# Two couples of embeddings looked up with one-hot rows, sums over eight steps, and a ring of kernel chunks in a pairwise-product tower

### Which function is being tuned?

```python
e = jnp.stack([tbl_0[ids[:, 0]], tbl_1[ids[:, 1]], ..., tbl_31[ids[:, 31]]], axis=1)
rows, cols = np.triu_indices(32, k=1)
p, q = e[:, rows, :], e[:, cols, :]
pij = jnp.einsum('bpe,dpe,bpd->bp', p, kernel, q)      # kernel: (64, 496, 64)
z = pij @ W.T + b                                      # W: (256, 496)
h = jnp.concatenate([z, dense_ctx], axis=1)
h = jnp.maximum(h @ W_top1 + b_top1, 0.0)
h = jnp.maximum(h @ W_top2 + b_top2, 0.0)
y = h @ W_top3
```

### Which lines change?

The first two couples of the first half are no longer gathered. Their four tables (1,000 to 1,250 rows) are loaded whole, 125 partitions by 8 or 10 rows. VectorE compares the ids with the row numbers of a block to make one-hot rows, 34 blocks in all, and TensorE multiplies the table's block by them, which gives the couple already transposed. GpSimd begins with couple 2, and gathers for the second half once the tables are used. The products are summed over eight steps at a time, with sixteen product buffers in place of eight; the last eight steps of all are summed in two fours. Transposes of the second half, and the last ones of the first half, come in pairs of couples where listed, and behind sums or two steps later. The kernel blocks go through a ring of eight chunks and are loaded twice. The three slots of contractions stay.

```diff
-FIRST_CHUNKS = 4
-CHUNK_LEAD = 12
+CHUNK_SLOTS = 8
+FIRST_CHUNKS = 3
+CHUNK_LEAD = 16
+LOOKED_UP = 2
+LOOKUP_ROWS = (1000, 1000, 1000, 1250)
+LOOKUP_PARTS = 125
+LOOKUP_MAX = max(LOOKUP_ROWS) // LOOKUP_PARTS
+ONEHOT_SLOTS = 8
+LATE_COUPLE = 11
+COUPLE_GROUPS = ([(c, 1) for c in range(LOOKED_UP, 12)] + [(12, 2), (14, 1), (15, 1)],
+                 [(c, 2) for c in range(0, COUPLES, 2)])
 WARM_UPS = 10
 T_SLOTS = 3
-SUM_STEPS = 4
+SUM_STEPS = 8
 SUM_LAG = 2
-PROD_SLOTS = 8
+PROD_SLOTS = 16
 STRIP = 32
 FILL_STEPS = 32
 DENSE_STEP = 58
 MLP_LOADS = 9
+MLP_LOAD_CHUNK = 12
...
+def sum_ends(h):
+    ends = list(range(SUM_STEPS, N_STEPS + 1, SUM_STEPS))
+    return ends if h < HALVES - 1 else ends[:-1] + [N_STEPS - SUM_STEPS // 2, N_STEPS]
+SUMS = [(h, start, end) for h in range(HALVES) for start, end in zip([0] + sum_ends(h), sum_ends(h))]
+def summed_with(step):
+    h, i = divmod(step, N_STEPS)
+    return next(b for b, (g, start, end) in enumerate(SUMS) if g == h and i < end) + 1
...
+    last = HALVES - 1
+    for h, start, end in SUMS:
+        if (h, end) != (last, N_STEPS):
+            due(h * N_STEPS + end - 1 + SUM_LAG, "sums", h, start, end)
+    for h in range(last):
+        end = h * N_STEPS + N_STEPS - 1 + SUM_LAG
+        due(end + 2, "z_early", h)
+        due(end + 2, "z_late", h)
+        due(end + 4, "h1", h, 0)
+        due(end + 6, "h1", h, 1)
+        due(end + 8, "h2", h)
+        due(end + 10, "y", h)
...
+        for c, count in COUPLE_GROUPS[h]:
+            at = h * N_STEPS + first[c] - 1
+            if h > 0 or c >= LATE_COUPLE:
+                at = max(k for k in after if k < at and any(item[0] == "sums" for item in after[k]))
+            if any(item[0] == "couples" for item in after.get(at, [])):
+                at += 2
+            due(at, "couples", h, c, count)
+    plan = [("lookup", 0, c) for c in range(LOOKED_UP)] + after.get(-1, [])
+    for step in range(HALVES * N_STEPS):
+        plan.append(("step",) + divmod(step, N_STEPS))
+        plan += after.get(step, [])
+    plan += [("z_early", last), ("sums",) + SUMS[-1], ("z_late", last), ("h1", last, 0), ("h1", last, 1),
...
-        kw = sb("kw", [P, CHUNKS * CHUNK_COLS])
+        kw = sb("kw", [P, CHUNK_SLOTS * CHUNK_COLS])
+        row_of = sb("row_of", [LOOKUP_PARTS, sum(LOOKUP_ROWS) // LOOKUP_PARTS])
...
+        tbl = [emb[0:LOOKUP_PARTS, HBT + f // 2, f % 2 * LOOKUP_MAX * D:(f % 2 + 1) * LOOKUP_MAX * D]
+               for f in range(2 * LOOKED_UP)]
+        onehot = et[0:LOOKUP_PARTS, COUPLES - ONEHOT_SLOTS:, HB:]
+        ids_all = pij[0:LOOKUP_PARTS, HALVES - 1, :, :].bitcast(I32)
...
+        lookup_order = [x for m in range(LOOKED_UP) for x in lookup_blocks(m)]
...
+            def load_chunk(k):
+                slot = k % CHUNK_SLOTS
+                sp.dma_start(kw[:, slot * CHUNK_COLS:(slot + 1) * CHUNK_COLS],
+                             k_chunks[k % CHUNKS]).then_inc(chunk_loaded[slot], 16)
+            def load_lookup(m):
+                sp.dma_start(ids_all[:, 2 * m:2 * m + 2, :],
+                             ids_t[2 * m:2 * m + 2, :].unsqueeze(0).broadcast_to([LOOKUP_PARTS, 2, HB])
+                             ).then_inc(lookup_ids_loaded[m], 16)
+                for f in (2 * m, 2 * m + 1):
+                    sp.dma_start(tbl[f][:, 0:LOOKUP_ROWS[f] // LOOKUP_PARTS * D],
+                                 tables[f].rearrange("(p c) d -> p (c d)", p=LOOKUP_PARTS)
+                                 ).then_inc(tables_loaded[f], 16)
...
+            sp.dma_start(row_of[:, :], row_numbers).then_inc(row_of_loaded, 16)
+            for m in range(LOOKED_UP):
+                load_lookup(m)
...
+            for k in range(HALVES * CHUNKS):
+                if k >= FIRST_CHUNKS:
+                    sp.wait_ge(t_ready, max(chunk_steps(k)[0] - CHUNK_LEAD, 1))
+                if k >= CHUNK_SLOTS:
+                    sp.wait_ge(t_ready, chunk_steps(k - CHUNK_SLOTS)[1] + 1)
+                load_chunk(k)
+                if k == MLP_LOAD_CHUNK:
+                    for load in mlp_loads:
+                        sp.dma_start(*load).then_inc(mlp_loaded, 16)
...
-                for c in range(COUPLES):
+                if h > 0:
+                    pool.wait_ge(onehot_used, len(lookup_order))
+                for c in range(LOOKED_UP if h == 0 else 0, COUPLES):
...
+                if kind == "lookup":
+                    act.wait_ge(onehot_used, sum(len(lookup_blocks(m)) for m in range(item[2] + 1)))
+                    nc.scalar.activation(et[:, item[2], cols(h)], ps[:, LOOKUP_BANK[item[2]], 0:HB],
+                                         ACT.Copy).then_inc(et_ready, 1)
+                elif kind == "couples":
+                    c, count = item[2:]
+                    act.wait_ge(transposed, COUPLE_USES.index(item) + 1 - LOOKED_UP)
+                    nc.scalar.activation(et[:, c:c + count, cols(h)],
+                                         ps[:, TP, 0:count * HB].rearrange("p (c b) -> p c b", b=HB),
+                                         ACT.Copy).then_inc(et_ready, 1)
...
+            for i, (f, c, row) in enumerate(lookup_order):
+                if i >= ONEHOT_SLOTS:
+                    dve.wait_ge(onehot_used, i - ONEHOT_SLOTS + 1)
+                dve.wait_ge(row_of_loaded, 16)
+                dve.wait_ge(lookup_ids_loaded[f // 2], 16)
+                nc.vector.tensor_scalar(onehot[:, i % ONEHOT_SLOTS, :], ids_all[:, f, :], row_of[:, row:row + 1],
+                                        None, ALU.is_equal).then_inc(onehot_ready, 1)
...
+            def look_up(m):
+                for i, (f, c, row) in enumerate(lookup_order):
+                    if f // 2 == m:
+                        pe.wait_ge(tables_loaded[f], 16)
+                        pe.wait_ge(onehot_ready, i + 1)
+                        half = f % 2 * D
+                        nc.tensor.matmul(ps[half:half + D, LOOKUP_BANK[m], 0:HB], tbl[f][:, c * D:(c + 1) * D],
+                                         onehot[:, i % ONEHOT_SLOTS, :], start=(c == 0),
+                                         stop=(c == LOOKUP_ROWS[f] // LOOKUP_PARTS - 1)).then_inc(onehot_used, 1)
+            def transpose_couples(h, first, count):
+                pe.wait_ge(et_ready, COUPLE_USES.index(("couples", h, first, count)))
+                for c in range(first, first + count):
+                    pe.wait_ge(gathered[h][c], 16 * 2 * HBT)
+                    for b in range(HBT):
+                        to = (c - first) * HBT + b
+                        last = nc.tensor.transpose(ps[:, TP, to * P:(to + 1) * P],
+                                                   emb[:, h * HBT + b, 2 * c * D:2 * (c + 1) * D], ident[:, :])
                 last.then_inc(transposed, 1)
...
+                k = h * CHUNKS + at // 8
+                pe.wait_ge(chunk_loaded[k % CHUNK_SLOTS], 16 * (k // CHUNK_SLOTS + 1))
+                pe.wait_ge(et_ready, max(couple_taken(h, c) for group in groups for c in group))
                 wait_slot("step", h, i)
...
+            def sum_pairs(h, start, end):
+                pe.wait_ge(prod_ready, h * N_STEPS + end)
+                f = start // FILL_STEPS
+                if start % FILL_STEPS == 0 and (h or f):
                     pe.wait_ge(pij_ready, fill_taken(h, f - 1) if f else fill_taken(h - 1, FILLS - 1))
-                for x in range(2 * SUM_STEPS):
-                    s = h * N_STEPS + done + x // 2
-                    at = (within + x // 2) // 2
-                    last = nc.tensor.matmul(ps[STRIP * (x % 4):STRIP * (x % 4 + 1), ACC, :],
-                                            sel[:, STRIP - 2 - 2 * at:2 * STRIP - 2 - 2 * at],
-                                            prod[:, s % PROD_SLOTS, x % 2, :],
-                                            start=(at == 0), stop=(at == FILL_STEPS // 2 - 1))
...
```

More of the change, by code:

```diff
@@ L67 @@
 N_STEPS = len(STEPS)
-SUMS = N_STEPS // SUM_STEPS
 FILLS = N_STEPS // FILL_STEPS
 W_CHUNKS = 2 * FILLS
+def sum_ends(h):
[5 more added lines that the diff above has]
+    return next(b for b, (g, start, end) in enumerate(SUMS) if g == h and i < end) + 1
 def make_plan():
@@ L78, in make_plan @@
             first.setdefault(c, i)
-    plan = []
     after = {}
@@ L83, in due @@
         after.setdefault(step, []).append(item)
-    for h in range(HALVES):
[L86 to L105, removed]
+    last = HALVES - 1
[10 more added lines that the diff above has]
+        due(end + 10, "y", h)
+    for h in range(HALVES):
+        for c, count in COUPLE_GROUPS[h]:
[10 more added lines that the diff above has]
+    plan += [("z_early", last), ("sums",) + SUMS[-1], ("z_late", last), ("h1", last, 0), ("h1", last, 1),
              ("h2", last), ("y", last)]
@@ L111, with couple_taken, lookup_rows @@
 SLOT_USES = [item for item in PLAN if item[0] in ("step", "z_early", "h1", "h2", "y")]
[L112 to L120, removed]
-def fill_taken(h, f):
-    last = FILL_STEPS * (f + 1) // SUM_STEPS - 1
```

(97 more changed lines are left out.)

### Where does the old version spend its time?

One profiled execution on the slowest core, in us unless ns is written; L12 is line 12 of the kernel. 1 busy time (PEld: TensorE's weight loads), 2 busy tenths in 40 slices (PEclk: granted clock), 3 DMA queues, 4 the chain that ended last, 5 costly groups with the idle time before them and its releaser, 6 DMA issues.

```text
span 249.8 us, 4139 instructions
## 1 busy us (share of the span) xinstructions
PE 224.9 (90%) x1732; PEld 140.1 (56%) x1732; DVE 153.3 (61%) x138; ACT 23.1 (9%) x53; POOL 122.2 (49%) x134
## 2 busy tenths in 40 slices
PE   6112969999999999999899999999999999999896
PEld 6001725555556656656348675666566555556484
DVE  0000555777787777878954333777887877877320
ACT  2000100000001000020121302000001000000021
POOL 5777777777777777777777777710000000000000
PEclk9655688999999999999999999999999999999999
DMA  6411133333333333851111111100000000000000
GB/s 224 159 26 26 42 98 111 110 113 111 113 110 112 113 110 113 300 173 29 21 29 26 26 29 26 26 13 0 3 1 3 0 3 0 0 3 0 3 0 0
DMA packets 8371, 15.02 MB, mean 60 GB/s; under 512 B 2977, under 2 KB 3617, under 8 KB 8354
## 3 DMA queue, kind: packets, MB, share of 16 engines
q1 hardware_dynamic: 4258, 10.56, 12.3%
q0 software_dynamic: 4096, 4.20, 8.5%
HBM read 14.75 MB, written 0.00 MB: 59 GB/s over the span
## 4 chain that ended last, share of the span: by engine, by line
PE 84%; POOL 9%; issue 3%; DMA 2%; ACT 1%
PE ps L430 46%; PE ps L445 24%; POOL emb L297 9%; PE ps L413 4%; PE ps L457 3%; PE ps L493 3%; PE ps L501 3%; DMA emb<-in_tbl,ids_sb 1%; DMA ids_sb<-in_ids 1%; PE ps L509 1%; PE ps L490 1%; ACT et L309 0%; ACT pij L313 0%; ACT emb L333 0%; ACT y_sb L337 0%
## 5 line engine op out<-in xcount | busy, mean ns | idle before, releaser
L353 DVE TENSOR_TENSOR prod<-ps,et 128x1024 f32<-128x1024 f32 x128 | 149.1, 1218 | 81.5 <-PE ps L430 81.4
L297 POOL DMA_INDIRECT emb<-in_tbl,ids_sb x128 | 121.5, 949 | 40.1 <-issue 38.7
L430 PE MATMUL ps<-et,kw 64*128 64x256 f32 x1024 | 125.1, 390 | 0.0
L430 PEld LDWEIGHTS ps<-et,kw 64*128 64x128 f32 x1024 | 96.3, 190 | 31.9 <-issue 21.6
L445 PE MATMUL ps<-prod,sel 128*32 128x512 f32 x512 | 63.5, 611 | 0.0
L413 PE MATMUL ps<-ident,emb 128*128 128x128 f32 x64 | 14.8, 315 | 20.3 <-DMA emb<-in_tbl,ids_sb 18.6
L445 PEld LDWEIGHTS ps<-prod,sel 128*32 128x32 f32 x512 | 13.8, 110 | 30.1 <-issue 22.0
L413 PEld LDWEIGHTS ps<-ident,emb 128*128 128x128 f32 x64 | 6.9, 148 | 36.3 <-issue 20.0
L309 ACT ACTIVATE et<-ps 128x256 f32<-128x256 f32 x32 | 12.3, 384 | 154.2 <-PE ps L413 154.2
L457 PE MATMUL ps<-pij,w_sb 128*128 128x256 f32 x32 | 7.7, 388 | 0.8 <-ACT pij L313 0.8
L493 PE MATMUL ps<-emb,w_sb 128*128 128x256 f32 x32 | 8.2, 382 | 0.0
(11 more groups left out here) (21 smaller groups left out, 13.9 us busy)
## 6 DMA issues: line engine op xcount, KB each, us to landing
kw<-in_k_chunks SPq DMA_DIRECT2D x16, 512.0 KB, 3.5
emb<-in_tbl,ids_sb POOLq DMA_INDIRECT x128, 2.4
w_sb<-in_w SPq DMA_DIRECT2D x2, 512.0 KB
w_sb<-in_w_t SPq DMA_DIRECT2D x1, 512.0 KB
w1d_raw<-in_w_dense SPq DMA_DIRECT2D x1, 256.0 KB
dense_raw<-in_dense_t SPq DMA_DIRECT2D x1, 256.0 KB
ids_sb<-in_ids SPq DMA_DIRECT2D x1, 64.0 KB, 1.8
bp_sb<-in_b_pair SPq DMA_DIRECT2D x1, 1.0 KB
```

What stands on the lines that cost most here:

```text
L297: pool.indirect_dma_start(emb[:, bt, f * D:(f + 1) * D], None, tables[f], bass.IndirectOffsetOnAxis(ids_sb[:, f, bt:bt + 1].bitcast(U32), ...
L353: nc.vector.tensor_tensor(prod[:, s % PROD_SLOTS, :, :].rearrange("p j (g b) -> p j g b", b=HB), t.rearrange("p j (g b) -> p j g b", b=HB) ...
L430: last = nc.tensor.matmul(t[:, jj, x * HB:(x + 1) * HB], kw[own, (at + x) * P:(at + x + 1) * P], et[own, right, cols(h)], start=True, stop ...
```

### What were the times without the change?

| | before |
|---|---|
| median of three runs | 252.4 us |
| profiled execution: its own time, and its span | 251.59 us, 249.8 us |
| TensorE matmuls busy | 224.9 us (90%) |
| VectorE busy | 153.3 us (61%) |
| GpSimd busy (issues 128 gathers) | 122.2 us (49%) |
| TensorE's waits for gathers, ahead of transposes | 18.6 us in 5 waits, longest 4.4 us |
| TensorE's waits for ScalarE's copies of transposes | 1.7 us in 3 waits |
| granted TensorE clock, 10 to 20, 20 to 30, 30 to 40, 40 to 60 us | 0.50, 0.55, 0.83, 1.00 of full speed |
| TensorE busy in the same stretches | 1.90, 5.77, 7.86 of 10 us, 20.00 of 20 us |

### Faster or slower?

New time over old: 1.0259, so slower.

The kernel took 258.39 us, the median of four runs (257.52 to 259.28), against 252.28 us for the kernel before in the same comparison: 1.0259 times as long, with a 95% interval of 1.0216 to 1.0301. That is outside the predicted range, and on the other side.

What follows compares the result with a forecast made beforehand. The prediction took the gathers to bound the kernel until about 40 us and TensorE from then on. Start, halves and steps summed as 252.4 - 9 - 1.7 + 3.5 = 245 us, with a range of 237.5 to 250.5 us.

Steps and rivals of the forecast that it cites:

- The start: Before the steps: later gathers of the first half come 10 us sooner, 1.85 us of work moves behind; about 9 us less.
- the 34 lookups: At the start: lookups overlap the gathers of the later couples and are done at 13 to 17 us.
- The reasoning about the gathers: At the start: with couples 0 and 1 looked up, every later gather of the half comes 10 us sooner.
- the half clock: At the start: one-hot rows and lookups at half clock might last past 20 us and slow the gathers.
- The forecast's way to a slower kernel: Lookups past 20 us, start gives only 5 us, no transpose hides, sums cost 10 us: about 256 us; slower 0.07.
- Sums of eight: Steady state: VectorE runs dry, a round takes 11.8 us for 11.0; 0.7 us more in each of 15 rounds, 10 us.
- Transposes: Among the steps: transposes of 0.37 us hide in TensorE's slack, which returns about 6 to 7 us.
- the steps behind the start: Steady state: longer sums less hidden transposes, net 3 to 4 us more, entered as 3.5 us.
- Between the halves: At the change of halves: the waits for single transposes go, 1.7 us less.
- The second load of the kernel blocks: Kernel blocks loaded twice: the second load lies under the work.

### Why was the prediction wrong?

The forecast was 245 us, 7 us faster; the kernel was 2.6% slower, 258.39 against 252.28 us. Two things make the outcome. The lookups ended so late that the start gave back nothing of what was expected, and everything behind the start came out 7.3 us longer (210.4 us from the start of VectorE's product of step 10, with steps counted from 0, to the end of the profiled span, for 203.1 us before), because sums of eight let VectorE run dry and because transposes stand directly before the steps that need them.

**The start, expected 9 us shorter, came out even: the failed step.** The prediction let the 34 lookups end at 13 to 17 us beside the gathers, and had no term for the loads of the tables. They ended at 27.2 us, and the product of step 10 started at 46.95 us for 46.75 before. The reasoning about the gathers was right: with the two couples replaced by constants, step 10 came 9.9 us before that of a kernel that gathers them all. In single traces the new plan with all couples gathered reached step 10 at 48.76 us, 2.0 us behind the kernel before, and the lookups as they stand won only 1.8 us of that back. The cause is the form of the loads: each load of a table, and of the ids beside it, fills 125 partitions. From 18 to 20 us, while TensorE waited for the last table, only its load and gathers ran, and the load took 28.3% of the 16 DMA engines, about 4.5 engines (an estimate from this share). With the same bytes in loads of 112 and 13 partitions, TensorE's waits for tables fell from 8.1 to 1.5 us, the lookups ended at 16.6 us, step 10 came at 36.92 us, 10.0 us sooner, and the kernel took 249.2 us, 0.989 times the kernel before (0.983 to 0.995). That one edit is worth about 9 us. The Trainium skill, page "DMA: Bandwidth & Descriptors", section "Why a DMA increments its semaphore by 16 and not by 1", states that such a load uses the largest number of engines up to 16 that divides the slowest dimension of both its sides. Worked out by that rule it is 5 for 125 and 16 for 112, and the trace agrees with the 5 in the 4.5 engines read off above. No run cut the loads at another place, so it is not shown apart that the count of partitions decides, and not that there are two loads in place of one.

**Chunks and clock added to it, but less.** With one kernel chunk asked for at first in place of three, the last table was waited for until 19.4 us in place of 21.0, step 10 came at 43.65 us, 3.3 us sooner, and the time was 256.59 us, too near 258.39 to be told apart by the intervals (1.017 to 1.027 and 1.022 to 1.030). The granted clock stood at 0.50 from 9 to 15 us in the kernel after, behind a stretch of 3 us in which TensorE did nothing but wait for the first table, and at 0.68 and 0.75 in the two stretches from 21 to 27 us, behind one in which it was busy 0.66 of 3 us; with split loads it stood at 1.00 from 3 us on. The lookups' own time was 13.4 us in the kernel after and 9.7 us with split loads, so of the 10.6 us by which they ended sooner 3.7 us go with the clock and 6.6 us with the waits. So the half clock, which the forecast had named as a risk, followed from the late tables. The forecast's way to a slower kernel, lookups past 20 us with no transpose hidden, about 256 us, came near to what happened; it took the clock for the reason and not the loads.

**Sums of eight, expected to lengthen a round from 11.0 to 11.8 us: right.** A round is eight steps and their sums; without a transpose it measured 11.71 us. With half of VectorE's products left out, the eight contractions of a round fell from 8.14 to 7.11 us and the sum stayed at 3.57 us, so VectorE's pace, not TensorE's work, sets the round. In rounds of four steps TensorE set the pace and VectorE idled 0.89 us of 5.51; with eight, VectorE has two products left to do while TensorE sums for 3.6 us, idles 2.6 to 3.5 us in each round, and does not catch up. That this is so because only three slots lie between the two is argued from the code: no run had more of them. Set back to four, the sums alone bring 252.02 us, 1.0001 times the kernel before (0.997 to 1.004), 6.4 us under the kernel with eight. The forecast had 15 such rounds for 10 us: from step 10 to 26, where other waits stretched the steps, sums of four won nothing (27.04 us for 26.59).

**Transposes, expected to give 6 to 7 us back by hiding in TensorE's slack: wrong.** The prediction read the new places as "among the steps" and missed that a couple now stands directly before the step that reads it. TensorE does the 0.44 us transpose and then idles 0.52 to 0.56 us for ScalarE's copy, nine such waits for 4.7 us, and slack in VectorE's pace cannot hide a wait on the path of the contraction itself. Placed one step earlier, the transposes cost 0.37 us each; the product of step 26 starts 4.8 us sooner, and the kernel took 254.24 us, 1.0082 times the kernel before (1.005 to 1.011). Transposes that stand behind sums hide nothing either: a round with that of one couple took 12.08 us and one with a pair 12.30 us, 0.37 and 0.59 us more than one without, since VectorE already waits for the next contraction there. So the steps behind the start, forecast 3.5 us longer on balance, came out 8.7 us longer in the three stretches from step 10 to 26, 26 to 58 and 74 to 122.

**Between the halves, expected 1.7 us less: about right, partly by luck.** From step 58 to step 74 the kernel after takes 38.60 us, before 39.93, 1.3 us less. The three waits for copies of single transposes did go. But three waits of TensorE for VectorE's products, 1.95 us together, came in there, which the forecast did not have, so other savings made up for them. The second load of the kernel blocks lay under the work, as forecast: no wait of TensorE for a chunk shows in the trace.

Split loads, four-step sums and earlier transposes were each run alone. Together they were not tried; their gains need not add.

### What carries over to other kernels?

When a change replaces many small transfers by a few large ones, look at the partition count of the load before its bytes: read the DMA share while that load runs alone, and if it is far below one, cut it, as here where 112 of 125 partitions, a multiple of 16, went into a load of their own and the lookups ended 10.6 us sooner. When batching one engine's work, follow the engine that feeds on it through a whole round: here a batch of 3.6 us stood against two products of 1.13 us that were left to do, and the longer batch saved 0.34 us of TensorE's time and cost 1.03 us. And in a plan that interleaves stages, check what stands between a producer's output and its first reader, since "one step earlier" can shrink to nothing when an insertion point moves from ahead of a step to behind it.

### What did the hardware show that was not expected?

- Loads over 125 partitions and gathers moved 146 GB/s, at a DMA share of 0.41 (18 to 21 us); the chunk loads of the kernel before, with the same gathers, moved 371 GB/s at a share of 1.00 (3 to 6 us). Splitting off 13 of the 125 partitions in the six loads of ids and tables moved a whole kernel by 3.6% (258.39 to 249.2 us).
- Three short waits can cost a clock step in one kernel and none in another. Between the halves TensorE waits 0.28, 0.83 and 0.84 us for products, in the kernel after and in the one with two couples given. In the first the clock stayed at 1.00. In the second it fell to 0.84 and then 0.73 of full speed in two stretches of 4 us, so one part of each ran at the half level of 1.2 GHz, and the sum of eight steps behind it took 4.42 us in place of 3.64. TensorE had been busy 2.52 of 4 us ahead of the lower stretch, and 2.41 of 4 us in the kernel that kept its clock; what decides between the two is not shown by these runs.
- The lookups beat couples that cost nothing. With split loads the product of step 10 started at 36.92 us, sooner than the 38.85 us of the kernel that has couples 0 and 1 for nothing: there TensorE waited for gathers, and the granted clock was 0.56 from 9 to 18 us and 0.51 from 27 to 34 us; with the lookups it was 1.00 throughout. That the lookups' work kept it up is argued from these two traces.
